# Router scores taken ahead of the step's SiLUs, and router logits ahead of the MLP's second block

### What is the reference?

```python
# layer 1 on x (4, 1024, 128)
y = _rmsnorm(x, norm_w)
x2 = x + depthwise_conv3(y) + conv_b + ssm(y)        # ssm: h = tanh(a) * h + b * y over the tokens
z = _rmsnorm(x2, mlp_norm_w)
h = silu(z @ w_gate + b_gate) * (z @ w_up + b_up)    # 128 -> 512
x1 = _layernorm(x + (x2 + h @ w_down + b_down))
# layer 2: mixture of 64 experts, 8 for each token, and a shared MLP
scores = sigmoid(x1 @ gate_w.T)                      # 64 experts in 8 groups
choice = scores + gate_bias                          # best 4 groups by their top 2, best 8 experts in them
rw = normalized(scores at the 8 chosen) * 2.5
routed = einsum('eth,te->th', expert_mlps(x1), rw)
out = _layernorm(x1 + routed + shared_mlp(x1))
```

### What does the change do?

Chunks 0, 2, 3 and 4 get the order that chunk 1 has. On PE the four logit matmuls go between the first and the second MLP block of the step. On ACT the layer-norm step is followed by the Sigmoid table, the copy of the transposed x1, the scores, and the Silu table, and then by the SiLUs 0, 1, 2 and 3. The pair of table loads (Sigmoid, Silu) around the scores behind SiLU 1 goes. VectorE's program is the same.

```diff
@@ TensorE, step(k)
                 if route:
                     transpose_x1(c, k)
-                if c == EARLY:
+                if route and c < ROUTED:
                     logits(c)
                 if mlp:
                     mlp_block(k - 1, 1)
-                if route and c != EARLY and c < ROUTED:
-                    logits(c)
@@ ScalarE, for k in range(NC + 1)
-                if k - 2 == EARLY:
+                if route and k - 2 < ROUTED:
                     nc.scalar.preload_act_table(ACT.Sigmoid)
                     take_x1(k - 2)
                     scores(k - 2)
                 if mlp:
                     nc.scalar.preload_act_table(ACT.Silu)
-                if route and k - 2 != EARLY:
+                if route and k - 2 >= ROUTED:
                     take_x1(k - 2)
                 if mlp:
                     silu(k - 1, 0)
                     silu(k - 1, 1)
                 neighbour(k + 1)
-                if route and k - 2 != EARLY and k - 2 < ROUTED:
-                    nc.scalar.preload_act_table(ACT.Sigmoid)
-                    scores(k - 2)
-                    nc.scalar.preload_act_table(ACT.Silu)
                 if mlp:
                     silu(k - 1, 2)
```

### Where does the old version spend its time?

One profiled execution on the slowest core, in us unless ns is written; L12 is line 12 of the kernel. 1 busy time (PEld: TensorE's weight loads), 2 busy tenths in 40 slices (PEclk: granted clock), 3 DMA queues, 4 the chain that ended last, 5 costly groups with the idle time before them and its releaser, 6 DMA issues.

```text
span 706.3 us, 13664 instructions
## 1 busy us (share of the span) xinstructions
PE 633.1 (90%) x3792; PEld 520.9 (74%) x3793; DVE 484.4 (69%) x1223; ACT 343.8 (49%) x673; POOL 463.2 (66%) x471
## 2 busy tenths in 40 slices
PE   2997688878888879999999998999999999999992
PEld 1564565655544479999999998999999986666661
DVE  5458859997267737776767676775356568959686
ACT  7497176762542225554555553555555544422522
POOL 6100177777777777777777777722777777777772
PEclk9999889999999979999999998999999999999996
DMA  7998996111131137777777886776888774311221
GB/s 235 412 393 222 403 412 254 53 46 53 50 111 52 53 103 211 223 224 224 222 223 222 220 225 188 204 205 178 232 234 222 215 214 142 108 52 52 68 66 49
DMA packets 141798, 128.49 MB, mean 182 GB/s; under 512 B 11542, under 2 KB 127086, under 8 KB 141294
## 3 DMA queue, kind: packets, MB, share of 16 engines
q1 hardware_dynamic: 127430, 98.73, 45.0%
q0 software_dynamic: 14336, 29.39, 13.7%
HBM read 56.77 MB, written 71.30 MB: 181 GB/s over the span
## 4 chain that ended last, share of the span: by engine, by line
PE 71%; DVE 18%; ACT 6%; issue 3%; DMA 1%; POOL 0%; DVEq 0%; ACTq 0%; SPq 0%
PE GU L847 18%; PE OT L867 13%; PE XT L836 7%; PE HT L856 6%; PE GU L904 5%; PE GU L905 5%; PE XT L913 5%; PE OT L649 3%; DVE arena L1260 2%; PE GU L632 2%; PE GU L633 1%; DVE arena L1268 1%; PE GU L779 1%; ACT arena L948 1%; PE MI L624 1%
## 5 line engine op out<-in xcount | busy, mean ns | idle before, releaser
L546 POOL DMA_INDIRECT xs_dram<-x1r,slots x224 | 227.0, 1013 | 131.5 <-issue 64.0
L554 POOL DMA_INDIRECT arena<-os_dram,slots x224 | 221.5, 989 | 93.1 <-issue 56.7
L847 PE MATMUL GU<-wgu_sb,arena 128*128 x832 | 145.8, 319 | 0.0
L847 PEld LDWEIGHTS GU<-wgu_sb,arena 128*128 128x128 f32 x832 | 127.6, 194 | 1.7 <-issue 1.2
L1479 DVE TENSOR_TENSOR mlpw_sb<-GU,mlpw_sb 128x352 f32<-128x352 f32 x104 | 54.6, 525 | 107.2 <-ACT mlpw_sb L1101 98.6
L867 PE MATMUL OT<-wd_sb,arena 88*128 x832 | 112.0, 278 | 0.9 <-ACT ol L1111 0.9
L1111 ACT ACTIVATE ol<-OT 128x512 f32<-128x512 f32 x104 | 62.1, 597 | 98.4 <-PE OT L867 98.4
L867 PEld LDWEIGHTS OT<-wd_sb,arena 88*128 88x128 f32 x832 | 102.4, 194 | 2.0 <-issue 1.5
L1101 ACT ACTIVATE mlpw_sb<-GU 128x352 f32<-128x352 f32 x104 | 48.3, 464 | 59.9 <-PE GU L847 59.3
L1488 DVE COPY arena<-HT 88x512 f32<-88x512 f32 x104 | 70.3, 676 | 0.0
L1094 ACT ACTIVATE arena<-XT 128x512 f32<-128x512 f32 x104 | 61.7, 593 | 11.2 <-PE XT L836 11.2
(11 more groups left out here) (182 smaller groups left out, 893.5 us busy)
## 6 DMA issues: line engine op xcount, KB each, us to landing
arena<-xs_dram SPq DMA_DIRECT2D x104, 256.0 KB
os_dram<-ol SPq DMA_DIRECT2D x104, 256.0 KB
xs_dram<-ol SPq DMA_DIRECT2D x8, 2048.0 KB, 23.0
xs_dram<-ol SPq DMA_DIRECT2D x4, 2560.0 KB, 53.5
wgu_sb<-wgu_dram SPq DMA_DIRECT2D x1, 5632.0 KB
xs_dram<-x1r,slots POOLq DMA_INDIRECT x224, 2.6
arena<-os_dram,slots POOLq DMA_INDIRECT x224, 3.1
wd_sb<-wd_dram SPq DMA_DIRECT2D x1, 2816.0 KB
```

What stands on the lines that cost most here:

```text
L546: g.indirect_dma_start(out=xs[b], out_offset=bass.IndirectOffsetOnAxis(ap=slots[:, c:c + 1], axis=0), in_=x1r[:, t, :], in_offset=None).th ...
L554: return g.indirect_dma_start(out=gbuf[:, c % 2, i, k, :], out_offset=None, in_=os[batch_of(c)], in_offset=bass.IndirectOffsetOnAxis(ap=sl ...
L847: ins = mm(GU[:, 2 * r + i // 2, (i % 2) * 2 * I:(i % 2 + 1) * 2 * I], xg[:, r, i * P:(i + 1) * P], wgu_sb[:, bass.ds(at[i], 2 * I)], star ...
```

### What were the times without the change?

| | |
|---|---|
| time, median of 3 runs | 705.51 us (704.43 to 706.37) |
| the profiled execution, own time | 708.01 us |
| its span | 706.3 us |
| PE busy | 633.1 us (90%) |
| VectorE (DVE) busy | 484.4 us (69%) |
| POOL busy | 463.2 us (66%) |
| ScalarE (ACT) busy | 343.8 us (49%) |
| chain that ended last, by engine | PE 71%, DVE 18%, ACT 6%, issue 3%, DMA 1% |
| mean granted TensorE clock | 0.965 |

### Did it help?

The kernel now needs 1.7% more time.

The change made the kernel slower. In the first comparison it took 716.81 us (median of 8 runs, 715.22 to 718.63) against 704.94 us before (8 runs, 702.48 to 706.37), a ratio of 1.0172 with a 95% interval of 1.0150 to 1.0193. In a second comparison, with the last experiment, it took 720.70 us against 703.22 us, 1.0237 (1.0193 to 1.0281).

A forecast was written before the change was run, and what follows sets the result against it. The prediction took the front end's serial chain through all engines as the bound. Delays of 5.5 us (chunks 0 and 2) and 4.7 us (chunks 3 and 4) sum to 10.2 us, giving 715.5 us, range 711.5 to 718.5.

The forecast's parts named there:

- The front end is a serial chain, and work put ahead of SiLU 0 lengthens it.: Front end, through all engines: the change puts work ahead of SiLU 0 in four steps, 10.2 us in sum.
- 2.75 us a step where ACT led (chunks 0 and 2), 2.35 us where VectorE's choice led (chunks 3 and 4), 10.2 us in all.: Front end: SiLU 0 or the hidden product waits for added work, 5.5 us for chunks 0 and 2, 4.7 for 3 and 4.
- the 0.67 us that the sum has for SiLU 0: Steps of chunks 3 and 4: SiLU 0's share, 0.67 us, of the hidden product's wait of about 2.35 us.
- The removed load and the scores behind SiLU 1 are off the chain.: Each changed step: the removed table load, 1.28 us, and these scores lie while VectorE does the convolution.
- The chain runs through SiLU 0 and the first hidden product.: Inside a front-end step: SiLU 0, first hidden product on VectorE, MLP block 2 on PE, ending with the down projection.
- The durations of the rows before hold after.: Changed steps, priced at earlier times: logits 1.0, scores 0.38, table load 1.28, SiLU 0 0.67 us.
- The delay reaches the end.: Behind the front end: the chain itself starts shared stage and experts, so nothing later gives the 10.2 us back.

The follow-up runs named there:

- the last experiment: The whole change run once more, nothing edited, against the kernel before on the same chip: 720.70 us, ratio 1.0237.

### Why was the prediction right, and where it fell short?

The main cause of the slowdown: in four steps of the front end the SiLUs of the MLP on ScalarE now wait for the logits, for the scores that are taken from them, and for a table load. With TensorE kept at work ahead of the logits by filler matmuls (of constants, whose results nothing reads), so that its clock did not fall there, the whole change cost 10.0 us (714.87 against 704.90 us). The rest of the measured 11.9 us (716.81 against 704.94 us), and of the 17.5 us in a second comparison (720.70 against 703.22 us), goes with TensorE's clock as far as the traces show: in the change its logits and MLP block 1 ran mostly at 1.2 instead of 2.4 GHz. The prediction was 715.5 us, with a range of 711.5 to 718.5 us. The first comparison lies in it and the second 2.2 us above it, and it is partly luck that the first came so close, since the clock was not foreseen.

- *The front end is a serial chain, and work put ahead of SiLU 0 lengthens it.* Right. The four changed steps grew by 5.03, 4.98, 3.49 and 3.10 us in the trace (of an execution of 721.9 us, 5.1 us above the median), the other three by at most 0.05 us.
- *2.75 us a step where ACT led (chunks 0 and 2), 2.35 us where VectorE's choice led (chunks 3 and 4), 10.2 us in all.* Right for ScalarE's part. At the full clock the change cost 3.01, 3.04, 2.50 and 2.60 us in these steps, and 10.0 us in all. ScalarE's order alone, with filler ahead of MLP block 2, cost 10.9 us (714.14 against 703.22 us), and 3.20, 3.21, 2.50 and 2.60 us in the steps. One reading was off without effect: the 0.67 us that the sum has for SiLU 0 is the row of VectorE's hidden product, and SiLU 0 took 0.69 us.
- *The removed load and the scores behind SiLU 1 are off the chain.* Right: neither is on the chain of waits of the kernel before in these steps. ACT's busy time fell by 4.8 us, and the steps still grew.
- *The chain runs through SiLU 0 and the first hidden product.* This step failed for the change as it was run. The prediction counted the logits ahead of SiLU 0 but had no term for MLP block 1, which on TensorE now stands behind the x1 copy and the logits. In the trace after, in the step of chunk 2, the chain runs from the x1 copy through logits (1.97 us) and block 1 (1.81 and 1.72 us) to SiLU 1 and the convolution. In all four changed steps logits and block 1 are on it. With TensorE kept at work by filler it does run through SiLU 0, as was said: in the step of chunk 0 block 1 is then done at 48.0 us, as SiLU 0 begins. TensorE's order alone cost 9.3 us (714.17 against 704.90 us), and 7.3 us with its clock kept (712.21 us; the intervals of the two overlap). In the whole change this lies mostly beside ScalarE's delay, and a step pays the later of the two branches, not the sum. That is why a sum with one of them left out came close.
- *The durations of the rows before hold after.* This failed too, and it is a term that is missing: 1.9 us between the medians with and without filler (716.81 and 714.87 us, with intervals that overlap), more in the second comparison. The logits went from 1.00 to 1.97 us. TensorE had stood still for 1.25 us ahead of them, waiting for the x1 copy, where it had gone on with block 1 before. ScalarE's order alone shows the same at another place, in the step of chunk 0: PE stood still for 3.35 us ahead of block 2, most of blocks 2 and 3 ran at half speed, and the kernel took 721.35 us (16.5 us over the kernel before); with filler ahead of block 2 the blocks ran at the full clock, and it took 714.14 us (10.9 us over).
- *The delay reaches the end.* Right. The experts began 16.04 us later in the profiled execution, of 16.26 us at the end of the front end. The span grew by 13.8 us.

The Trainium skill, "TensorE: Matmul & The Clock Gate", Part 1 on the clock gate, lists two states of the gate, half and full rate, and says that the number of slow matmuls at a kernel's start differs between runs of the same kernel. The traces agree on the two levels, and show such a difference in the middle of a kernel too: the granted clock was 0.50 to 0.51 over logits and block 1 in the steps of chunks 2 and 3 and 1.00 in the stretch ahead of them, and the logits of chunk 2 took 1.97 us in one profiled execution of the change and 1.10 us in the other.

What stays open is how large the clock's part is in a given run: 1.9 us by the first comparison, and 6.6 us by the second (17.5 us, against the 10.9 us of ScalarE's order with filler on the same chip, a kernel that differs in TensorE's order too). The times of the change roughly follow the mean granted clock of the whole execution: 715.2 us at 0.970, 718.5 us at 0.959 and 722.0 us at 0.954, while the four runs of the change with filler had 0.970 to 0.974.

### What carries over to other kernels?

Before an off-chain table load is saved by pulling its user forward, ask what that user itself waits for: everything behind it in the engine's program inherits that wait, here logits, scores and a table load ahead of SiLUs that need none of them. When an instruction is moved on TensorE, price what it now stands in front of as well, and read the clock of that stretch: independent matmuls that fill a wait, like MLP block 1 here, also keep the clock. Where two engines are both delayed, run each part of the change alone: the parts cost 16.5 and 9.3 us here and the whole 11.9 us (17.5 us in the second comparison), so they don't add up.

### What did the runs show of the hardware?

- A pause of TensorE of 1.25 us behind a stretch of little work was followed by a granted clock of 0.50 to 0.51 over 5.5 to 5.6 us in three of the four changed steps of one execution of the change, and of 0.63 over 4.6 us in the fourth. It does not always follow: in the kernel with TensorE's order alone, the logits of chunk 2 took 1.10 us after the same pause. With useless matmuls in the pause the logits took 1.10 us in all four steps of the whole change, and the granted clock was 1.00 over logits and block 1 in each.
- Ten, 14 or 24 records of useless matmuls a step (two for each matmul) cost nothing that can be seen, as long as they end before the work they precede is released (2.90 us of them in a wait of 3.5 us).
- A table load took 1.28 us, and SiLU 0 started 0.01 us behind it; the activation ahead of the load ended 0.02 us before it began (46.29 + 0.38 = 46.67, load at 46.69, SiLU at 47.98). The Trainium skill, "ScalarE: Activation LUTs", section "What ACT_TABLE_LOAD costs", gives 1283 ns, which agrees, and a drain of about 1380 ns beside it, which is not seen here. The measurement decides: a switch of tables in this kernel costs 1.3 us.
